# One stage for the first layer norm and the second projection, with x1 turned on TensorE into the projection's source

**Trace summary.** One profiled execution on the slowest core, in us unless ns is written; L12 is line 12 of the kernel. 1 busy time (PEld: TensorE's weight loads), 2 busy tenths in 40 slices (PEclk: granted clock), 3 DMA queues, 4 the chain that ended last, 5 costly groups with the idle time before them and its releaser, 6 DMA issues. The chain is left out here.

```text
span 3111.9 us, 53366 instructions
## 1 busy us (share of the span) xinstructions
PE 2762.0 (89%) x20496; PEld 2011.2 (65%) x20496; DVE 1870.7 (60%) x3145; ACT 1278.9 (41%) x2497; POOL 1415.0 (45%) x1292
## 2 busy tenths in 40 slices
PE   7999799999963359997999999999995899699999
PEld 6887577777742248884555555555553677578777
DVE  5332677777755554434667776677664888444443
ACT  1221355555544311112666666666662333122222
POOL 0000588888852300001888888888883444100000
PEclk9999799999975579997999999999996999899999
DMA  6554444444449975542223222232223321312210
GB/s 246 203 190 151 124 125 125 126 126 126 126 121 180 153 220 209 200 180 90 80 73 84 72 82 81 72 83 75 79 60 119 95 85 62 142 45 97 93 41 34
DMA packets 235741, 363.76 MB, mean 117 GB/s; under 512 B 38336, under 2 KB 139328, under 8 KB 235488
## 3 DMA queue, kind: packets, MB, share of 16 engines
q1 hardware_dynamic: 235488, 360.34, 39.4%
HBM read 223.87 MB, written 135.28 MB: 115 GB/s over the span
## 5 line engine op out<-in xcount | busy, mean ns | idle before, releaser
L698 ACT ACTIVATE cross_weights<-cross_et 128x512 f32<-128x512 f32 x1024 | 531.8, 615 | 365.1 <-PE cross_et L584 362.1
L768 DVE TENSOR_REDUCE cross_shift<-cross_mx 128x1 f32<-128x1024 f32 x512 | 590.3, 1210 | 140.4 <-PE cross_mx L567 140.4
L737 POOL TENSOR_TENSOR cross_chain<-cross_chain,cross_weights 128x1024 f32<-128x1024 f32 x192 | 454.7, 2400 | 0.0
L764 DVE CUSTOM_DVE_ANT_0 self_mx<-self_mx,self_tri 128x128 f32<-128x128 f32 (+7 forms) x512 | 374.9, 777 | 69.6 <-PE self_mx L567 65.2
L698 ACT ACTIVATE self_weights<-self_et 128x512 f32<-128x512 f32 x576 | 304.1, 608 | 254.7 <-PE self_et L584 254.7
L737 POOL TENSOR_TENSOR cross_chain<-cross_weights 128x1024 f32<-128x1024 f32 x128 | 312.5, 2442 | 147.8 <-ACT cross_weights L698 147.7
L567 PE MATMUL cross_mx<-cross_k_stack,cross_q_stack 97*128 97x512 f32 x1024 | 360.3, 434 | 18.9 <-DMA cross_k_stack<-len_mask 17.4
L584 PE MATMUL cross_et<-cross_q_stack,cross_k_stack 99*128 99x512 f32 x1024 | 351.6, 414 | 6.3 <-ACT cross_weights L698 1.7
L727 POOL TENSOR_TENSOR self_pair<-self_weights 128x896 f32<-128x896 f32 (+3 forms) x256 | 328.6, 1308 | 0.0
L584 PEld LDWEIGHTS cross_et<-cross_q_stack,cross_k_stack 99*128 99x128 f32 x1024 | 192.8, 189 | 117.1 <-ACT cross_weights L698 78.0
L601 PE MATMUL cross_acc<-cross_weights,cross_v 128*32 128x256 f32 x4096 | 250.3, 385 | 0.0
(11 more groups left out here) (188 smaller groups left out, 4923.9 us busy)
## 6 DMA issues: line engine op xcount, KB each, us to landing
self_k_stack<-k_split SPq DMA_DIRECT2D x192, 128.0 KB
self_q_stack<-q_split SPq DMA_DIRECT2D x192, 128.0 KB
cross_k_stack<-k_split SPq DMA_DIRECT2D x192, 128.0 KB
cross_q_stack<-q_split SPq DMA_DIRECT2D x192, 128.0 KB
proj_raw<-in_xt SPq DMA_DIRECT2D x16, 1024.0 KB, 8.5
v_heads<-proj_v_batch SPq DMA_DIRECT2D x8, 2048.0 KB, 7.6
q_split<-proj_stage0hi SPq DMA_DIRECT2D x16, 512.0 KB, 3.8
q_split<-proj_stage0lo SPq DMA_DIRECT2D x16, 512.0 KB, 4.7
```

The source lines that it names most:

```text
L698: act.activation(pt[n % 2][buffer][:, at:at + width], et[m % E_BANKS][:, 0:width], ACT.Exp, scale=SCALE)\
L737: pool.tensor_tensor(chain[n % 2][c][:, :], so_far[:, :], pt[n % 2][i][:, :], ALU.add).then_inc(sum_done, 1)
L764: dve.tensor_tensor_reduce(out=scores(n, j, 0, end), in0=scores(n, j, 0, end), in1=tri_sb[:, S - end:S], scale=-1.0, scalar=3e38, op0=ALU.add,
L768: dve.tensor_reduce(out, scores(n, j, 0, S), AX.X, ALU.max, negate=True).then_inc(mx_read, 1)
```

**Starting point.**

| | us |
|---|---|
| median of 3 runs (lowest, highest) | 3120.34 (3117.07, 3120.93) |
| the profiled execution, its own time | 3113.65 |
| its span in the trace | 3111.9 |
| PE busy | 2762.0 (89%) |
| DVE busy | 1870.7 (60%) |
| ACT busy | 1278.9 (41%) |
| POOL busy | 1415.0 (45%) |

**Reference program.**

```python
def mha(x, kv, Wq, Wk, Wv, mask, causal):
    m = mask[:, None]
    Q = einsum('bsd,hdk->bhsk', x, Wq) * m
    K = einsum('bsd,hdk->bhsk', kv, Wk) * m
    V = einsum('bsd,hdk->bhsk', kv, Wv) * m
    energy = einsum('bhsk,bhtk->bhst', Q, K)
    lengths = sum(energy[:, :, 0, :] != 0, axis=-1)      # per batch and head
    energy = where(cols >= lengths, -inf, energy)        # and cols > rows, if causal
    out = softmax(energy / sqrt(dk)) @ V * m
    return out.reshape(B, S, H * dk)

mask0 = 1 - all(x == 0, axis=2)
z  = mha(x, x, Wq1, Wk1, Wv1, mask0, causal=True)
x1 = layernorm(x + z, ln1_g, ln1_b)                      # the first layer norm
mask1 = 1 - all(x1 == 0, axis=2)
z  = mha(x1, context, Wq2, Wk2, Wv2, mask1, causal=False)  # begins with the second projection
x2 = layernorm(x1 + z, ln2_g, ln2_b)
z  = (relu(x2 @ fc1_w.T + fc1_b) * mask0 @ fc2_w.T + fc2_b) * mask0
x3 = layernorm(x2 + z, ln3_g, ln3_b)
out = x3 + softmax(x3 @ context.T) @ context             # per batch
```

**Patch.** The stage of the layer norm and that of the second projection become one. The norm of batch 0 comes first, by itself, while the weights are loaded and split. Then each batch of the projection is twelve steps of two blocks, and in the steps of batch b the eight tiles of batch b + 1 are normalized: TensorE turns one z tile and one x1 tile at the head of a step. The turned x1 goes from its PSUM bank straight into the projection's source, split into high and low on the way (ScalarE, VectorE), so x1t is neither stored nor loaded. The masking of the context moves from VectorE to GpSimd, which also applies gain and shift in two operations; the mean and the scale are applied in one ScalarE operation. The norm works in place in a ring of 7 x tiles and 4 z tiles, with one PSUM bank for turned z and one for turned x1, instead of rings of 4 and 2. The first projection and the other stages are untouched.

```diff
-def norm1(nc, stage, ident, x_rows, z_t, den, g_row, b_row, keep0, keep1, x1_rows, x1t, key_mask):
+def norm_project(nc, stage, ident, x_rows, z_t, den, g_row, b_row, keep0, keep1, x1_rows, key_mask, kv_src,
+                 wq, wk, wv, sel, iota, scr):
...
+        R, RZ = 7, 4
+        STEPS = 12
+        BLOCKS = 2 * STEPS
...
+        pj = [s.bank(f"pj{i}") for i in range(4)]
+        e0 = [s.bank(f"e0{i}") for i in range(NS)]
+        z_rows, turned = s.bank("z_rows"), s.bank("turned")
...
+            def load_tile(b, c):
+                n = NC * b + c
+                if n >= R:
+                    sp.wait_ge(x1_out[n % R], 16 * (n // R))
+                    sp.wait_ge(x1_turned, n - R + 1)
+                    sp.wait_ge(abs1_done, n - R + 1)
+                sp.dma_start(x[n % R][:, :], x_rows[b, c * P:(c + 1) * P, :]).then_inc(x_in[n % R], 16)
+                wait(sp, y_done, n - RZ + 1)
+                sp.dma_start(z[n % RZ][:, :, :], z_t[b, :, row_block(c, True)].rearrange("(g p) s -> p g s", p=P))\
+                  .then_inc(z_in[n % RZ], 16)
+            def load_source(b, h):
+                if b:
+                    sp.wait_ge(split, 2 * (b - 1) + h + 1)
+                else:
+                    sp.wait_ge(w_split, 1 if h == 0 else 3)
+                sp.dma_start(raw[h][:, :, :], kv_src[b, :, h * HALF:(h + 1) * HALF].rearrange("(t p) s -> p t s", p=P))\
+                  .then_inc(raw_in[h], 16)
...
+            def step(b, j):
+                if j == 0 and b:
+                    store_values(b - 1)
+                if 1 <= j <= 2 * NG:
+                    store_stage(b, (j - 1) // NG, (j - 1) % NG)
+                if j == 10:
+                    store_lengths(b)
+                if b + 1 == B:
+                    return
+                if 3 <= j < NC + 3:
+                    store_tile(b + 1, j - 3)
+                if 4 <= j:
+                    store_mask(b + 1, j - 4)
+                if j + 2 < NC:
+                    load_tile(b + 1, j + 2)
+                if j >= 10 and b + 2 < B:
+                    load_tile(b + 2, j - 10)
+                if j == 6:
+                    for h in range(NS):
+                        load_source(b + 1, h)
+                if j == 8:
+                    load_keep(b + 1, 0)
+                if j == 11:
+                    load_keep(b + 1, 1)
...
+        @block.tensor
+            def turn_x1(b, c):
+                n = NC * b + c
+                pe.wait_ge(x1_done, n + 1)
+                wait(pe, x1t_lo, n)
+                for d in range(ND):
+                    last = pe.transpose(turned[:, d * P:(d + 1) * P], x[n % R][:, d * P:(d + 1) * P], ident[:, :])
+                last.then_inc(x1_turned, 1)
...
+            def feature_block(b, which, g, h):
+                if b == 0:
+                    pe.wait_ge(w_split, which + 1)
+                if which:
+                    pe.wait_ge(split, 2 * b + h + 1)
+                else:
+                    pe.wait_ge(x1t_lo, NC * b + 4 * h + 4)
...
+            def step(b, j):
+                if b + 1 < B and 1 <= j <= NC:
+                    turn_z(b + 1, j - 1)
+                if b + 1 < B and j >= 4:
+                    turn_x1(b + 1, j - 4)
+                if j < 2 * NG:
+                    for h in range(NS):
+                        if b == 0 and j == 0 and h:
+                            for c in range(4, NC):
+                                turn_x1(0, c)
+                        feature_block(b, j // NG, j % NG, h)
+                    if j > NG:
+                        energies0(b, j - NG - 1)
+                else:
+                    value_block(b, 2 * (j - 2 * NG))
+                    if j == 2 * NG:
+                        energies0(b, NG - 1)
+                    value_block(b, 2 * (j - 2 * NG) + 1)
+            pe.wait_ge(ready, 2)
             turn_den()
-            for c in range(3):
+            pe.wait_ge(rden_done, 1)
+            for c in range(NC):
                 turn_z(0, c)
-            batches(pe, batch)
+                if c >= 4:
+                    turn_x1(0, c - 4)
+            for b in range(B):
+                for j in range(STEPS):
+                    step(b, j)
...
+        @block.scalar
+            def normalize(b, c):
+                n = NC * b + c
+                act.wait_ge(offset_done, n + 1)
+                act.activation(x[n % R][:, :], x[n % R][:, :], ACT.Identity, scale=rs[n % R][:, 1:2], bias=rs[n % R][:, 3:4])\
+                   .then_inc(xn_done, 1)
+            def turned_hi(b, c):
+                n = NC * b + c
+                act.wait_ge(x1_turned, n + 1)
+                if b and c == 0:
+                    act.wait_ge(pj_done, BLOCKS * (b - 1) + 8)
+                act.activation(src[0][0][:, :, c * P:(c + 1) * P], turned[:, :].rearrange("p (t s) -> p t s", t=ND), ACT.Copy)\
+                   .then_inc(x1t_hi, 1)
...
+            def step(b, j):
+                if b + 1 < B:
+                    if j >= 4:
+                        turned_hi(b + 1, j - 4)
+                    if j < NC:
+                        abs_x(b + 1, j)
+                    if 2 <= j < NC + 2:
+                        normalize(b + 1, j - 2)
+                    if 3 <= j < NC + 3:
+                        abs_x1(b + 1, j - 3)
+                for x in range(2):
+                    if j < 2 * NG:
+                        if b == 0 and j == 0 and x:
+                            for c in range(4, NC):
+                                turned_hi(0, c)
+                        first_half(b, j // NG, j % NG, x)
+                    else:
+                        value(b, 2 * (j - 2 * NG) + x)
...
+        @block.gpsimd
+            def offset(b, c):
+                n = NC * b + c
+                i = n % R
+                pool.wait_ge(ve_done, n + 1)
+                pool.tensor_tensor(rs[i][:, 1:2], rs[i][:, 0:1], half[:, :], ALU.pow).then_inc(rstd_done, 1)
+                pool.tensor_tensor(rs[i][:, 2:3], mv[i][:, 0:1], minus[:, :], ALU.mult).then_inc(negated, 1)
+                pool.wait_ge(rstd_done, n + 1)
+                pool.wait_ge(negated, n + 1)
+                pool.tensor_tensor(rs[i][:, 3:4], rs[i][:, 2:3], rs[i][:, 1:2], ALU.mult).then_inc(offset_done, 1)
+            def gain_shift(b, c):
+                n = NC * b + c
+                pool.wait_ge(xn_done, n + 1)
+                pool.tensor_tensor(x[n % R][:, :], x[n % R][:, :], g_sb[:, :], ALU.mult).then_inc(gained, 1)
+                pool.wait_ge(gained, n + 1)
+                pool.tensor_tensor(x[n % R][:, :], x[n % R][:, :], b_sb[:, :], ALU.add).then_inc(x1_done, 1)
+            def mask_source(b, h):
+                pool.wait_ge(keep_in[h], 16 * (b + 1))
+                pool.wait_ge(raw_in[h], 16 * (b + 1))
+                for d in range(ND):
+                    pool.tensor_tensor(raw[h][:, d, :], raw[h][:, d, :], keep[h][:, :], ALU.mult).then_inc(masked[h], 1)
+            def step(b, j):
+                if b and j == 0:
+                    mask_source(b, 1)
+                if b + 1 < B:
+                    if 1 <= j <= NC:
+                        offset(b + 1, j - 1)
+                    if 2 <= j < NC + 2:
+                        gain_shift(b + 1, j - 2)
+                    if j == NC + 2:
+                        mask_source(b + 1, 0)
...
+        @block.vector
+            def split_source(b, h):
+                cols = slice(h * HALF, (h + 1) * HALF)
+                wait(dve, pj_done, BLOCKS * b)
+                dve.wait_ge(masked[h], ND * (b + 1))
+                dve.tensor_copy(src[1][0][:, :, cols], raw[h][:, :, :]).then_inc(split_hi, 1)
+                dve.wait_ge(split_hi, 2 * b + h + 1)
+                dve.tensor_tensor(src[1][1][:, :, cols], raw[h][:, :, :], f32(src[1][0][:, :, cols]), ALU.subtract)\
+                   .then_inc(split, 1)
...
+            def residual(b, c):
+                n = NC * b + c
+                zn = z[n % RZ][:, :, :].rearrange("p d s -> p (d s)")
+                dve.wait_ge(z_turned, n + 1)
+                dve.tensor_tensor(zn.rearrange("p (h k) -> p h k", h=H), z_rows[:, :].rearrange("p (h k) -> p h k", h=H),
+                                  rden[:, c, b * H:(b + 1) * H].unsqueeze(2).broadcast_to([P, H, DK]), ALU.mult).then_inc(zn_done, 1)
+                dve.wait_ge(zn_done, n + 1)
+                dve.wait_ge(keep0_done, n + 1)
+                dve.scalar_tensor_tensor(x[n % R][:, :], zn, keep0[:, n, :], x[n % R][:, :], ALU.mult, ALU.add).then_inc(y_done, 1)
+            def moments(b, c):
+                n = NC * b + c
+                i = n % R
+                dve.wait_ge(y_done, n + 1)
+                dve.bn_stats(stats[i][:, :], x[i][:, :]).then_inc(stats_done, 1)
+                dve.wait_ge(stats_done, n + 1)
+                dve.bn_aggr(mv[i][:, :], stats[i][:, :]).then_inc(mv_done, 1)
+                dve.wait_ge(mv_done, n + 1)
```

(182 more changed lines are left out.)

252 lines of the change are left out of this document (159 added, 93 removed).

**Predicted.** The prediction took the norm stage as bound by transfers and the projection by TensorE. Its terms, 162 - 33 - 14 = 115 us less, took 3120 to 3005 us, with a range of 2975 to 3045.

**Outcome.** The edit saved 3.4% of the run time.

| | before | after |
|---|---|---|
| median of 4 runs, us (lowest, highest) | 3120.64 (3117.07, 3132.65) | 3012.99 (3008.03, 3019.88) |
| span of the profiled execution, us | 3111.9 | 3006.3 |
| PE busy, us | 2762.0 | 2740.2 |
| mean granted clock of TensorE | 0.926 | 0.946 |

The ratio of after to before is 0.9664, with a 95% interval of 0.964 to 0.9687. The time lies inside the predicted range, 8 us above the predicted 3005.

The account below looks back on a forecast made before the run.

Parts of the forecast that it names:

- The path without norm: First load of the norm to first projection block: 223.2 us falls to 60 us, removing about 162 us.
- The turns between blocks: Between projection blocks, 64 turns of 128 columns a batch add 7 to 15 us, 33 us in all.
- The waits: In the three batches of norm moved between blocks, 14 us allowed for in-order waits and for DMA.
- What bound the norm: Norm stage before the change: bound by its transfers, GpSimd idling 100.9 of 103.3 us behind the x1t store.
- The way to slower: Waits between blocks stretch steps, TensorE gets half clock for three batches: about 3230 us; chance of slower 0.04.

**Why the prediction was right, and where its terms were off.**

**The main cause.** Before, the layer norm and the projection behind it were two stages, one after the other. The change keeps only the norm of batch 0 ahead of the projection and takes the other three batches of it off the path, by running them between the blocks of a projection that TensorE bounds. It made the kernel 108 us faster (3120.6 to 3013.0 us, ratio 0.9664), and 100 us of that lie in the merged stage: 438.1 us instead of 538.3 for the two. Dropping the store of the turned copy of x1 (x1t) is the smaller part. With the stages left apart and only the x1t store taken away, the kernel gained 43 us; with the store put back into the merged stage, it lost 25 us of the 105 that the ratio gives. So merging itself is worth 62 us by the one order of steps and 80 by the other. With the x1t store and the small mask stores (128 values of 4 bytes for each tile) out of the way in both forms, the merged one was still 68 us faster by the ratios, and 81 by the two stages in the traces (392.6 against 473.7 us). What merging brings holds a second part that no run separates: the weights are loaded and split during the norm of batch 0, where before TensorE stood idle for 30.0 us between the norm and the first block (17.5 us with both kinds of stores gone).

**The path without norm: mis-sized by 19 us.** The prediction set 223 us from the first load of the norm to the first projection block against 60 us after the change, 162 us gained. The first block did come early, 49.4 us after the first load (946.57 - 897.21), which is 174 us less than before. But the second block began only at 981.74 us, 84.5 us after the first load, where before it began at 1126.89, 227.7 us after 899.19. That is 143 us gained. The difference is a hole of 22 us in which TensorE waited for a turned tile to be split, behind a ScalarE that waited 19.4 us for the x tile of batch 1. The prediction had the volume of the first batch's work, and did not follow what stands in front of what in ScalarE's order. The tile was late because its load took 16.3 us from issue to use (954.57 to 970.89 us); with the mask written as one row it took 2.9 us, and the hole was 5.6 us. With the first block and the turned tiles moved out first, the second block began at 960.52 us, but how much of that the whole kernel keeps is open: its ratio was 0.9646, whose interval overlaps that of 0.9664.

**The turns between blocks: right, at the low end.** The prediction added 7 to 15 us a batch for 64 turns of a 128 x 128 tile. With the mask stores replaced by one row a half batch, nothing was left but TensorE's work: 78.0 of 78.02 us busy at a granted clock of 1.00 in a batch with norm, and the last batch, without one, took 70.8 us. So 64 turns cost 7.3 us, 0.114 us each.

**The waits: mis-sized.** The prediction allowed 14 us for in-order waits and transfers over three batches. The two whole batches with norm took 92.8 and 85.8 us where 78.1 is TensorE's own time, so 22 us were lost in those two alone; without the small mask stores they took 78.2 each. From its second block on, batch 0 took 15 us more than before (90.1 against 75.0), and batches 1 and 2 took 29 more together (92.8 + 85.8 - 2 × 74.6), 44 in all against the 33 + 14 = 47 predicted. That these agree is luck. An estimate of the parts: the turns took 22 us instead of 33, the waits about 34 instead of 14, and a batch of blocks by itself took 70.8 us instead of 74.6, which gives 11 us back over three batches and was not in the prediction. The last batch has this gain too, 4 us, and the end of the stage took 2 us more. Then 143 - 44 + 4 - 2 = 101 us, near the 100 measured, where 115 were forecast. In the kernel before, TensorE waited 2.0 us for VectorE in such a batch at a mean granted clock of 0.98; in the last batch after, the clock was 1.00.

**What bound the norm: the right resource, half of the transfers.** The prediction read from the wait of GpSimd for the x1t store (100.9 us) that the norm was bound by its transfers, the x1t store at their head. That transfers bound it is right: from 905 to 1100 us the DMA share was 1.00 and the granted clock 0.50. (The prediction's 0.84 and 0.60 are of a window, 1030 to 1150 us, that reaches into the projection.) But the wait named the store that came last, and the smaller cost of the two. Each tile also stored its mask, 128 values of 4 bytes. With those stores replaced by one row of constant ones a batch, and x1t kept, the kernel before took 56 us less (ratio 0.9822), against 43 us less without the x1t store. With both gone it took 70 us less by the ratio (0.9775), far from the sum of 99, since VectorE then bounded the norm, 126 of 130 us busy. The change keeps the mask stores. In the merged stage they cost another 33 us (0.9664 to 0.9558).

**The way to slower** was that TensorE would be granted half clock between stretched steps. It did not happen: the granted clock was 0.94 and 0.98 in the batches with norm, and 0.50 where the norm ran by itself. The only long stretch at half clock that is left is the norm of batch 0 with the hole behind it.

The Trainium skill, page "DMA: Bandwidth & Descriptors", section "Specifications", says that a transfer needs at least 512 bytes for line rate and that the engines read, modify and write below it. The runs agree in direction, and give the price here: 32 stores of 0.5 KB in pieces of 4 bytes took 56 us of a stage bound by transfers. They do not show which mechanism is behind it.

**What to carry to other kernels.**

Where one stage is bound by TensorE and the one before it leaves TensorE at half clock, running the earlier stage's work for the next batch between the blocks of the TensorE-bound stage can take most of the earlier stage off the path: here three of four batches of a norm, for 62 to 80 us of 3120. Price it as the added TensorE instructions at full clock, and then follow each in-order engine through the first step, where the next batch's loads have had no time to land. Before that, look for the smallest transfers of the stage. A high DMA share with low GB/s was their sign here (1.03 at 187 GB/s with them, 0.79 at 243 without), and the wait that the trace names may be for a large store that only stands behind them. Here the mask alone, sent in one row, gave half of what the rewrite gave. Those runs stored constant ones, so what it costs to bring the computed mask into one row is still to be paid and was not measured.

**What the runs showed of the hardware that was not expected.**

- A store of 128 values of 4 bytes from 128 partitions (0.5 KB) took 7.9 us at the median to land in the norm stage before and 13.6 us in the merged one, about as long as stores of 256 KB beside it (8.9 and 11.1 us).
- Its neighbours pay for it: without the mask stores the merged stage's x1 rows landed in 3.3 us instead of 11.1, and its DMA share fell from 0.89 at 215 GB/s to 0.72 at 250 GB/s. An estimate of the price comes from two windows of 130 us that move the same, both without the x1t store: a share of 1.05 at 182 GB/s with 26 mask stores, and 0.58 at 181 GB/s with none. So 0.47 × 130 us × 16 engines = 978 us of engine time go to 26 × 128 packets of 4 bytes, about 0.29 us each. The kernel before (1.03 at 187 GB/s, 19 mask stores) against its form with the mask row (0.79 at 243) gives 0.36 us, if 187 GB/s would take a share of 0.61 at the second's rate.
- GpSimd is held up while VectorE splits a weight of 2048 columns: an operation of GpSimd on one value per partition, which takes 0.55 us in most places, also beside VectorE's operations on 512 columns, took 2.59 us there, and another, mostly of 0.19 us, took 2.00. VectorE's split took 3.23 us in the one case where it began during GpSimd's addition of a tile of 512 columns (2.12 us), and 2.29 us in the two others of the kernel after. These are single instructions of one trace.
